# Cross attention on eight cores: seven heads a chunk, fewer stack copies, first keys by depth, and a step time for each batch

**Profile.** One profiled execution on the slowest core, in us unless ns is written; L12 is line 12 of the kernel. 1 busy time (PEld: TensorE's weight loads), 2 busy tenths in 40 slices (PEclk: granted clock), 3 DMA queues, 4 the chain that ended last, 5 costly groups with the idle time before them and its releaser, 6 DMA issues.

```text
span 259.2 us, 5055 instructions; the slowest of 8 cores (254.8 to 259.2 us)
## 1 busy us (share of the span) xinstructions
PE 200.9 (78%) x1887; PEld 156.9 (61%) x1887; DVE 148.8 (57%) x277; ACT 125.1 (48%) x287; POOL 106.8 (41%) x142
## 2 busy tenths in 40 slices
PE   0059991495799569778779898979999959988984
PEld 0059960494796448466478586667665826655654
DVE  3455311225735725444747986858988844869762
ACT  1447643333113475667736866847663933722230
POOL 0052464423032352447434659536750441525423
PEclk9999997599569967979958999999999998999999
DMA  5999844787944976939944949925953051142232
GB/s 132 285 301 310 200 108 117 167 298 232 237 122 107 147 184 90 213 64 167 211 110 134 239 97 162 221 82 162 237 141 104 13 140 52 32 149 87 95 104 102
DMA packets 32880, 39.91 MB, mean 154 GB/s; under 512 B 3932, under 2 KB 27188, under 8 KB 32856
## 3 DMA queue, kind: packets, MB, share of 16 engines
q1 hardware_dynamic: 29743, 34.89, 55.7%
q10 hardware_dynamic: 3113, 4.70, 6.0%
HBM read 17.89 MB, written 5.08 MB: 89 GB/s over the span
## 4 chain that ended last, share of the span: by engine, by line
PE 50%; SPq 14%; DMA 14%; DVE 11%; issue 4%; ACT 3%; POOL 1%; ACTq 1%; DVEq 0%
DMA q_stack<-q_part 10%; PE r_ps L685 7%; SPq L464 6%; PE a_ps L586 5%; PE t_ps L643 5%; SPq L452 5%; PE r_ps L622 5%; PE a_ps L685 4%; DMA wk_land<-in_wk 4%; PE t_ps L630 4%; DVE m_sb L970 4%; PE b_ps L610 3%; DVE p_sb L984 3%; PE b_ps L685 2%; PE q_ps L563 2%
## 5 line engine op out<-in xcount | busy, mean ns | idle before, releaser
L970 DVE TENSOR_REDUCE m_sb<-a_ps 128x8 f32<-128x616 f32 x80 | 46.2, 619 | 35.3 <-PE a_ps L586 34.8
L984 DVE TENSOR_TENSOR p_sb<-r_ps,p_sb 120x512 f32<-120x512 f32 x80 | 51.6, 680 | 9.3 <-PE r_ps L622 8.9
L813 ACT ACTIVATE p_sb<-b_ps 120x512 f32<-120x512 f32 x80 | 45.7, 600 | 9.3 <-PE b_ps L610 9.2
L610 PE MATMUL b_ps<-q_stack,k_stack 108*120 108x256 bf16 x160 | 30.3, 294 | 12.1 <-issue 6.3
L586 PE MATMUL a_ps<-k_stack,q_stack 96*128 96x120 bf16 x320 | 25.9, 229 | 12.2 <-DVE m_sb L973 8.9
L1061 POOL TENSOR_TENSOR q_rest<-q_rest,q_part 128x256 f32<-128x256 f32 x24 | 16.0, 671 | 40.4 <-ACT q_rest L789 40.4
L586 PEld LDWEIGHTS a_ps<-k_stack,q_stack 96*128 96x128 bf16 x320 | 20.1, 104 | 20.6 <-DVE m_sb L973 11.1
L622 PE MATMUL r_ps<-inv_stack,bcast_sb 96*120 96x256 bf16 x160 | 30.2, 288 | 2.5 <-DVE p_sb L984 2.5
L610 PEld LDWEIGHTS b_ps<-q_stack,k_stack 108*120 108x120 bf16 x160 | 18.7, 142 | 18.5 <-issue 9.5
L1116 POOL TENSOR_TENSOR att_lo<-t_raw,att_hi 128x256 fp32r<-128x256 f32 x24 | 17.6, 732 | 25.1 <-ACT t_raw L860 25.1
L622 PEld LDWEIGHTS r_ps<-inv_stack,bcast_sb 96*120 96x120 bf16 x160 | 17.8, 137 | 11.5 <-DVE p_sb L984 9.6
(11 more groups left out here) (133 smaller groups left out, 443.8 us busy)
## 6 DMA issues: line engine op xcount, KB each, us to landing
q_stack<-q_part SPq DMA_DIRECT2D x48, 192.0 KB, 4.0
k_stack<-k_blk SPq DMA_DIRECT2D x45, 90.0 KB, 4.4
x_sb<-in_x_t SPq DMA_DIRECT2D x8, 384.0 KB, 8.3
xres<-in_x SPq DMA_DIRECT2D x8, 320.0 KB, 3.4
out<-xres SPq DMA_DIRECT2D x8, 320.0 KB, 2.5
v_rows<-v_pad ACTq DMA_DIRECT2D x6, 320.0 KB, 3.8
v_sb<-v_rows SPq DMA_DIRECT2D x8, 192.5 KB
inv_stack<-inv_part SPq DMA_DIRECT2D x24, 64.0 KB, 3.1
```

Of the source, the lines that this page charges most:

```text
L610: last = nc.tensor.matmul(score_bank(n)[:, h, :], k_stack[:, i, at, :], q_stack[:, i, at, :], start=True, stop=True)
L813: nc.scalar.activation(p_sb[:, b % PB, 2 * u:2 * u + 2, :], score_bank(PAIRS * b + u), ACT.Exp, scale=SCALE).then_inc(exp_done, 1)
L970: nc.vector.tensor_reduce(dst(first, first + 1), src[:, :, :, at:at + n], AX.X, ALU.max)
L984: nc.vector.tensor_tensor(both, norm_bank(PAIRS * b + u), both, ALU.mult).then_inc(p_done, 1)
```

**Starting point.**

| what | value |
|---|---|
| time, median of 3 | 261.89 us (261.54 to 263.45) |
| span of the profiled execution, slowest core | 259.2 us (cores 254.8 to 259.2) |
| busy: PE, PEld, DVE, ACT, POOL | 200.9, 156.9, 148.8, 125.1, 106.8 us |
| mean granted TensorE clock, cores | 0.901 to 0.926 |
| chain that ended last | PE 50%, SPq 14%, DMA 14%, DVE 11%, issue 4%, ACT 3% |
| DMA | 39.91 MB, 32880 packets |
| stack copies, count and median time to landing | `q_stack` from `q_part` 48, 4.0 us; `k_stack` from `k_blk` 45 + 3; `q_stack` from `m_t` 24; `inv_stack` 24, 3.1 us |
| `wk_land` (768 KB, one transfer) | 11.0 us to landing |

**Computes.**

```python
B, S, C = (64, 256, 320)          # batches, queries, channels; 8 batches a core
CA, HEADS, HD = 512, 20, 16
N_TXT, N_OBJ, N_OTH, N_IP = (77, 4, 4, 16)      # 101 keys in four segments
...
def _sdpa(q, k, v):
    s = jnp.einsum('bhqd,bhkd->bhqk', q, k) * scale
    p = jax.nn.softmax(s, axis=-1)
    return jnp.einsum('bhqk,bhkd->bhqd', p, v)
...
q = _heads(hidden_states @ to_q_w)
h_txt = _sdpa(q, _heads(ehs_txt @ to_k_w), _heads(ehs_txt @ to_v_w))
h_obj = ...   # own key and value weights, 4 keys
h_oth = ...   # own weights, 4 keys
h_ip = ...    # own weights, the remaining keys
out = _merge(h_txt) + _merge(h_obj) + _merge(h_oth) + _merge(h_ip)
out = out @ to_out_w + to_out_b + residual
```

**Patch.**

- A chunk of the query and key projections holds seven heads (112 columns) in place of eight, so the stacks have 21 slots in place of 24, ordered so that head n is slot n.
- Key stack copies: each of the six rows is copied for two batches at once (batches 0 and 1 still apart), and `k_stack` holds four batches in place of three. The three copies of the maxima become one, from an `m_t` that holds the 12 rows in order.
- The first key tiles run as their tokens and weights arrive, in four slices of the depth 512, with the tokens of four batches first; the text keys of the other four batches come later (`LATE_AT`). Weights are loaded in a layout with partitions first, on two queues.
- Values are formed behind the first stacks. They go through DRAM unpadded, come back for two batches at a time, and GpSimd spreads them into the padded tile.
- Query parts, projection banks and the raw attention tile are double-buffered; all users of the `q_ps` and `t_ps` banks share two banks of `t_ps` in turn. The probabilities lie in a ring of 28 pairs of heads in place of three batches.
- Each step has a time of its own for each batch, in place of one `PERIOD`.

```diff
-NC = 3
-SLOTS = 8 * NC
+NC, PLACES = 3, 7
+M = HD * PLACES
+SLOTS = NC * PLACES
...
-KTILES = [(c, b, HALF, 0) for b in (0, HALF) for c in range(NC)] + [(c, 0, B, 3) for c in range(NC)] + [(0, 0, B, SMALLS)]
+KTILES = ([(c, 0, HALF, 0) for c in range(NC)] + [(c, 0, B, 3) for c in range(NC)] + [(0, 0, B, SMALLS)]
+          + [(c, HALF, HALF, 0) for c in range(NC)])
...
-PERIOD = 180
...
-MAX_AT = (0, 18, 38, 61, 77)
...
+FIRST_AT = ((50, 86, 111, 137),)
+LATE_AT = ((266, 529, 590),)
+V_AT = ((302, 320, 347, 365, 383, 461, 507, 614, 637),)
...
+MAX_AT = (
+    (450, 479, 503, 525, 546), (566, 585, 607, 632, 658), (679, 707, 728, 749, 769), (837, 857, 882, 918, 955),
+    (1007, 1027, 1062, 1090, 1113), (1136, 1156, 1180, 1218, 1265), (1299, 1324, 1360, 1386, 1422), (1445, 1481, 1500, 1530, 1571),
+)
...
+            def first_keys(_, k):
+
+                pe.wait_ge(wk_low, k + 1)
+                pe.wait_ge(txt_low, k + 1)
+                for t in range(NC):
+                    text_keys(t, [k])
...
+            def stack_keys(b, row):
+
+                e, part = b // 2 % KR, KPART[row]
+                if b >= 2 * KR and row == 0:
+                    sp.wait_ge(b_done, PAIRS * (b - 2 * KR + 2))
+                sp.wait_ge(k_lo, KT_LATE if b < HALF else NKT)
+                if b < 2:
+                    dst, src = k_stack[row:NROW:NTERM, e, :, b, :, :], k_blk[:, part, b, :, :]
+                else:
+                    dst, src = k_stack[row:NROW:NTERM, e, :, :, :, :], k_blk[:, part, b:b + 2, :, :]
+                sp.dma_start(dst, src).then_inc(k_first if b == 0 else k_in[e], 16)
...
             def stack_maxima(b, _):
-                i = b % R
                 sp.wait_ge(mt_copied, b + 1)
-                for part in range(PARTS):
-                    row = NROW + NSEG * part
-                    sp.dma_start(q_stack[row:row + NSEG, i, :, :], m_t[:, part, :]).then_inc(m_in[i], 16)
+                sp.dma_start(q_stack[NROW:, b % R, :, :], m_t[:, :, :]).then_inc(m_in[b % R], 16)
...
+            def spread_values(b, _):
+
+                i = b % HB
+                pool.wait_ge(v_in, 16 * len(v_rows) * (b // 2 + 1))
+                if b == 0:
+                    pool.wait_ge(v_zero, 1)
+                if b >= HB:
+                    pool.wait_ge(v_done, 3 * (b - HB) + 3)
+                src = v_land[:, b % 2, :].rearrange("p (g j d) -> p g j d", g=G, j=4)
+                dst = v_sb[:, i, :, :].rearrange("p (g j) d -> p g j d", g=G)
+                nc.gpsimd.tensor_copy(dst[:, 0:G:2, :, 0:HD], src[:, 0:G:2, :, :])
+                nc.gpsimd.tensor_copy(dst[:, 1:G:2, :, HD:2 * HD], src[:, 1:G:2, :, :])
+                nc.gpsimd.tensor_copy(dst[:, G - 1, :, HD:2 * HD], src[:, G - 1, :, :]).then_inc(v_ready, 1)
...
-                nc.scalar.activation(m_t[:, :, :], mt_bank(), ACT.Copy).then_inc(mt_copied, 1)
+                nc.scalar.activation(m_t[:, :, :], mt_bank(b), ACT.Copy).then_inc(mt_copied, 1)
```

More of the change, by code:

```diff
@@ L143, in turns @@
-def turns(**times):
-    order = sorted((PERIOD * b + t, name, b, x) for name, row in times.items() for b in range(B) for x, t in enumerate(row))
+NV = 3
+CHUNKS = ((0, 8), (8, 16), (16, HEADS))
+RING = 28
+FIRST_PAIRS = 10
+LD_TXT = ((7, 12, 16, 21),)
+LD_X = ((45,), (115,), (203,), (301,), (520,), (545,), (676,), (808,))
+LD_IP = ((26,),)
+LD_SMALL = ((82,),)
+LD_ORDER = ((53,),)
+LD_OTH = ((92,),)
+LD_LATE = ((40,),)
+LD_IDENT = ((31,),)
+LD_DEN = ((35,),)
+LD_BCAST = ((76,),)
+LD_HALVES = ((137,),)
@@ new lines @@
+LD_SHIFT = ((128, 133),)
+LD_WV = ((142,),)
+LD_WV_IP = ((198,),)
+LD_WV_OBJ = ((273,),)
+LD_WV_OTH = ((278,),)
+LD_WO = ((158,),)
+LD_BIAS = ((87,),)
+V_STORE = ((356, 392, 403, 478, 509, 532, 589, 640, 666),)
+Q_LOAD = (
+    (241, 248, 254, 261, 267, 293), (360, 367, 373, 379, 386, 397), (446, 453, 459, 466, 472, 490), (769, 775, 782, 788, 795, 801),
+    (884, 897, 904, 936, 942, 948), (997, 1003, 1010, 1016, 1023, 1029), (1165, 1172, 1178, 1196, 1202, 1208),
+    (1357, 1363, 1369, 1376, 1382, 1389),
+)
@@ new lines @@
+O_AT = ((1096, 1117), (1249, 1269), (1429, 1464), (1535, 1553), (1686, 1702), (1814, 1826), (1904, 1921), (1985, 1997))
+LD_WK = ((7, 12, 21, 26),)
+LD_WK_IP = ((16,),)
+LD_WQ = ((31,),)
+LD_OBJ = ((46,),)
+HI_WK = ((35, 42, 83, 102),)
+HI_TXT = ((39, 76, 79, 98),)
+HI_WQ = ((129,),)
+HI_IP = ((112,),)
+HI_WIP = ((86,),)
+HI_LATE = ((155,),)
+HI_WV = ((272,),)
+HI_WVIP = ((312,),)
+HI_WO = ((288,),)
+X_AT = ((169,), (246,), (356,), (440,), (638,), (767,), (903,), (1172,))
+K_HIGH = ((152, 177, 180, 183, 186, 198, 268, 285, 548, 609),)
@@ new lines @@
+CLEAR_V = ((7,),)
+CLEAR_M = ((21,),)
+LO_WK = ((40, 49, 88, 118),)
+LO_TXT = ((45, 81, 85, 115),)
+LO_WQ = ((140,),)
+LO_IP = ((123,),)
+LO_WIP = ((100,),)
+LO_LATE = ((167,),)
+LO_WV = ((285,),)
+LO_WVIP = ((328,),)
+LO_WO = ((302,),)
+MIX_WO = ((316,),)
+K_REST = ((156, 181, 185, 208, 215, 234, 299, 312, 564, 625),)
+V_COPY = ((342, 346, 368, 456, 501, 521, 584, 635, 661),)
+MAXIMA = (
+    (460, 486, 509, 531, 552), (572, 592, 613, 639, 665), (685, 713, 735, 756, 775), (844, 864, 888, 941, 965),
+    (1013, 1037, 1070, 1099, 1121), (1142, 1166, 1190, 1237, 1279), (1307, 1331, 1369, 1393, 1430), (1463, 1487, 1507, 1557, 1579),
+)
@@ new lines, with turns @@
+T_LOW = (
+    (1032, 1039, 1086), (1099, 1203, 1237), (1312, 1392, 1399), (1408, 1486, 1506), (1627, 1656, 1674), (1743, 1784, 1805),
+    (1864, 1888, 1897), (1955, 1969, 1977),
+)
+BIAS_AT = ((731,), (771,), (1222,), (1365,), (1549,), (1636,), (1790,), (1919,))
+END = 2018
+def due(times, now):
+    for b, row in enumerate(times):
+        for x, t in enumerate(row):
+            if t == now:
+                yield b, x
+def turns(**tables):
+    order = sorted((t, name, b, x) for name, times in tables.items() for b, row in enumerate(times) for x, t in enumerate(row))
@@ new lines, in cross_attention @@
+        a_ps = ps("a_ps", [P, 2, 512], F32)
+        b_ps = ps("b_ps", [P, 2, 512], F32)
+        r_ps = ps("r_ps", [P, 2, 512], F32)
+        t_ps = ps("t_ps", [P, 2, 512], F32)
+        txt_in, wk_in = ring("txt_in", KC), ring("wk_in", KC)
+        txt_high, txt_low, wk_high, wk_low = sem("txt_high"), sem("txt_low"), sem("wk_high"), sem("wk_low")
+        ITEMS = ("wq", "ip", "wip", "late", "wv", "wvip", "wo")
+        LOADS = ITEMS + ("obj", "oth", "vobj", "voth", "small", "order", "ident", "den", "bcast", "halves", "bias", "shift0", "shift1")
@@ L256, in cross_attention @@
+        load_in = {n: sem(f"{n}_in") for n in LOADS}
+        high, low = {n: sem(f"{n}_high") for n in ITEMS}, {n: sem(f"{n}_low") for n in ITEMS}
+        wo_low = sem("wo_halves")
         k_proj, k_hi, k_rest, k_mid, k_lo = (sem(n) for n in ("k_proj", "k_hi", "k_rest", "k_mid", "k_lo"))
         small_proj, small_copied = sem("small_proj"), sem("small_copied")
-        v_zero, v_proj, v_cast = sem("v_zero"), sem("v_proj"), sem("v_cast")
+        v_zero, m_zero = sem("v_zero"), sem("m_zero")
@@ L279, in cross_attention @@
[L279 to L292, removed]
@@ L318, in out_bank @@
-        def out_bank(b, half):
-            return a_ps[:, half, :] if b == B - 1 else q_ps
-        def norm_bank(n):
-            return r_ps[0:NKEY, n % 2, :, :]
-        def score_bank(n):
-            return b_ps[0:NKEY, n % 2, :, :]
-        def q_bank(b, c):
-            if b == 0 and c == NC - 1:
-                return r_ps[:, 0, :, :].rearrange("p a q -> p (a q)")
-            return t_ps if b < FIRST_Q and c == 1 else q_ps
-        def run(early, step):
-            early()
-            for now in range(BEGIN, END):
-                step(now)
@@ L340, in fillers, with t_bank, mt_bank @@
-        def fillers(now):
-            return [v for v, t in enumerate(V_AT, FIRST_V) if t == now]
-        def splits(now):
-            return [item for item, t in zip((WV_IP, WO), SPLIT_AT) if t == now]
+        t_turn = turns(small=SMALL_AT, project=Q_AT, turn=MT_AT, sums=DENS, attend=ATTENDS, out=O_AT)
+        r_turn = turns(ip=(IP_AT[0][1:],), late=LATE_AT, value=V_AT)
+        def t_bank(name, b, x):
+            return t_ps[:, t_turn[name, b, x][0], :]
+        def mt_bank(b):
+            return t_bank("turn", b, 0)[0:SHIFT * PLACES, 0:NC * S // 2].bitcast(BF16).rearrange("p (a q) -> p a q", a=NC)
@@ new lines, in pair, with p_pair, p_head, k_bank @@
+        def pair(tensor, n):
+            return tensor[0:NKEY, n % 2, :].rearrange("p (h q) -> p h q", h=2)
+        def p_pair(n):
+            return p_sb[:, n % RING, :, :]
+        def p_head(b, n):
+            return p_sb[:, (PAIRS * b + n // 2) % RING, n % 2, :]
+        def k_bank(t):
+            if t < KT_IP:
+                return (a_ps[:, 0, :], a_ps[:, 1, :], b_ps[:, 0, :])[t]
+            if t == KT_IP:
+                return b_ps[:, 1, :]
+            if t == KT_SMALL:
+                return a_ps[:, 0, :]
+            return r_ps[:, r_turn[("ip", 0, t - KT_IP - 1) if t < KT_SMALL else ("late", 0, t - KT_LATE)][0], :]
```

(175 more changed lines are left out.)

997 lines of the change are left out of this document (367 added, 630 removed), and 16 rows, old and new, of tables (EXPS, NORMALISE, NORMS, SCORES).

**Predicted.** PE's work, which barely shrinks, was taken as the floor once its idle time was filled. The sum was 261.9 - 12 - 20 - 7 + 4 = 227 us, with a range of 210 to 246 us.

**After the run.** Change in run time: -12.8%.

The kernel takes 228.18 us (227.64 to 230.99, four runs) against 262.67 us for the kernel before in the same session: 34.5 us less by the medians, and a ratio of 0.872, 95% interval 0.867 to 0.876. The forecast was 227 us.

A forecast was written before the change was run, and what follows sets the result against it.

The forecast's parts named there:

- Fewer issues, so query copies that leave on time: Per batch, SyncE issues 17 or 18 transfers, before about 24 (11 us against 15), so query copies leave on time.
- 20 us of PE's idle time back behind the first maxima: Middle and last stretches: of the 32.5 us in which PE idles there, 20 us were expected back.
- 7 us from a higher clock: Middle stretch: a denser PE holds its clock nearer 0.96 than 0.90, saving about 7 us of 117.
- 4 us lost to late keys and values: Middle stretch: late keys and values pushed into it cost about 4 us.
- 12 us from the first stretch: From the start to the first maxima, at 60.5 us before: 12 us saved, after allowing for waits for the stacks.
- keys by depth: First stretch: PE begins when a quarter of the weights has landed, some 9 us sooner.
- leave the way to the first maxima: First stretch: values no longer stand ahead of the first maxima, where PE waited 9.6 us for low value weights.
- The way to a slower kernel: Fixed order fits real durations badly, engines wait, middle grows 25 us, time 275 us; slower by over 1%: 0.07.

**Why the prediction was right.**

- **The time.** 227 us was forecast, between 210 and 246 us, and 228.2 us were measured. The main cause of the 34.5 us is that copies to the stacks no longer stand in PE's way, by two means: fewer transfers on the way from one scores pass to the next, which is the larger, and an order of steps that leaves other work for PE while they run. With the old splitting of the copies put back the kernel took 246.1 us, with the old order put back 240.2 us, and with both 254.5 us, which is 26.3 of the 34.5 us. The rest is about what the first stretch gave.
- **The largest single part is the one copy of the maxima.** With three copies in place of one, and nothing else changed, the kernel took 245.7 us, 17.5 us more (15.5 us by the median of the cores' spans), and PE's waits for these copies rose from 1.4 to 10.1 us on one core. In the kernel before, one copy in place of three took some 12 us off by itself. In the piece of the chain that was read, the three copies held the way from the transposed maxima to the second scores for two further issues of 0.68 and 0.66 us, while the last of them landed no sooner (3.71 us for 42 KB, 3.90 us for 126 KB).
- **Fewer issues, so query copies that leave on time: right in direction, in part wrong in the place.** The prediction counted issues on SyncE's queue, 24 a batch against 17 or 18, and had the query copies as what PE waits for. They did stand in the chain of the kernel before, with 10% of it on its slowest core. But the count is not what pays: 18 issues more, for the keys, took 5.9 us, and 16 more for the maxima took 17.5 us. The copy that mattered most was that of the maxima, which the prediction didn't single out. Only with old order and old copies together were the query copies PE's longest wait behind the first maxima, 8.9 us.
- **20 us of PE's idle time back behind the first maxima.** PE was idle there for 32.5 us and is idle for 14.4 us, so 18.1 us came back. This term was well sized, though its reason named the wrong copy. That two query buffers helped was not tested: they stayed in every run.
- **7 us from a higher clock, 4 us lost to late keys and values.** These two terms were joined in PE's busy time behind the first maxima, which was to fall by 3 us and fell by 9.1 us, from 166.2 to 157.1 us. In the middle stretch, from the first to the last maxima, the granted clock rose from 0.90 to 0.97, close to the 0.96 that was forecast, and busy time fell by 3.0 us; behind the last maxima it fell by 6.1 us. That stretch also holds fewer matmuls, 410 against 472, so part of its 6.1 us is work done earlier and not saved.
- **12 us from the first stretch: mis-sized, and one of its reasons did not hold.** On the slowest cores the first maxima start at 55.0 us in place of 60.5 us, 5.5 us sooner; the median over the eight cores is 52.2 us in place of 60.4 us, some 8 us. PE did start 8.9 us sooner, at 7.2 us, as keys by depth were to give, and lost part of it to new waits: 3.1 us for the low weights of two further slices and 3.3 us for the low parts of the queries' input. But the values did not leave the way to the first maxima: 60 matmuls of theirs run ahead of them, 48 before, with 72 of query projections in place of 48. Only the wait for their weights went, from 9.6 to 0.4 us. On the slowest core PE idles 8.7 us less in this stretch and works 3.2 us more. Transfers were not the reason: with 1.1 MB of value weights left out, the first maxima came at 50.6 to 52.5 us. With the old order they came at 48.3 to 51.7 us, with 24 fewer matmuls of queries in front. A run with the value steps behind the first maxima was not made, so what they cost there is open.
- **The way to a slower kernel was real, but not here.** The prediction named an order that fits the real durations badly, with 275 us. One averaged list for all batches in this kernel gave 285.2 us.

That the total came within 1.2 us is luck in part: the terms that missed nearly cancel. On the slowest core the first stretch gave 6.5 us less than forecast and PE's busy time 6 us more.

**What to carry to other kernels.**

Look for the hand-over that stands alone between two passes of the busiest engine, and make it one transfer: taking two issues out of it was worth 12 to 18 us here, and 18 more issues elsewhere in the same queue cost 5.9 us. Test a finer order of steps and a shorter hand-over each with the other kept and both together: here their costs nearly added (12.1 and 17.9 us alone, 26.3 us together), while those of two splittings of copies did not (17.5 and 5.9 us alone, 17.9 us with both and a third). An order that fits badly loses much: one averaged list of step times cost 57.0 us. When a step is said to leave the way to another, count what still stands ahead of it in the engine's order.

**What the runs showed of the hardware.**

- A stack copy of 126 KB from 84 partitions landed in 3.90 us where it was on the slowest core's chain and in 4.80 us on core 2's, and the last of three copies of 42 KB in 3.71 us, or up to 4.75 us in other batches. Size told more for the key copies: 2.7 us for 78.8 KB with each batch on its own, 4.1 us for 157.5 KB, at the median. An issue on SyncE's queue mostly took 0.6 to 0.7 us, the one of 126 KB 0.81 to 0.89 us.
- PE's busy time for the same 1887 matmuls was longer where it idled more: 191.7 us on core 2 of the kernel after, 196.1 us there with three copies of the maxima, and 214.6 us on the slowest core with one averaged list. Between the first and the last maxima PE idled 9.0, 16.6 and 40.6 us in these three, at a granted clock of 0.97, 0.94 and 0.84.
- The cost of the longer hand-over was larger than the waits that the profile puts down to it: 13.9 us of span on core 2, of which 8.7 us are PE waits on these copies and 4.4 us longer busy time.
